# A lookup-and-interaction kernel: first one-hot table in two halves, its ids first in their queue, turns spread, layer two of tile 2 moved ahead of the last gram

## The edit

Four edits. (1) Table 0 is loaded in two halves of 4 chunks each, with a semaphore of its own for the first, and VectorE and TensorE work on it half by half: one-hots, rest and low of half 0, then of half 1; on TensorE three passes over 4 chunks twice, in the same bank. Its ids become the first DMA of ACT's queue, and `idx` moves from there to the front of SP's. (2) Turn (0, 6) moves from behind table 4 to behind table 5. (3) In tile 3 the order of turns becomes 0, 1, 2, 5, 3, 4 instead of 0, 1, 2, 3, 5, 4. (4) The few-turn of tiles 1 to 3 moves behind the last gram third, and in tile 3 layer two of tile 2 is ahead of the grams instead of behind them.

```diff
+HALF_COLS = CHUNKS * D // 2
-TURNS_AFTER = [[[1], [2, 3], [4, 5], [6]], [[1, 2], [3, 4], [5], []], [[1, 2], [3], [5], [4]]]
+TURNS_AFTER = [[[1], [2, 3], [4, 5], [6]], [[1, 2], [3, 4], [5], []], [[1, 2], [5], [3], [4]]]
-EARLY_TURNS = [[], [0], [1], [2, 3], [4, 5, 6], []]
+EARLY_TURNS = [[], [0], [1], [2, 3], [4, 5], [6]]
...
+        def half_of(half):
+            if half is None:
+                return range(CHUNKS), slice(0, 2 * HALF_COLS)
+            return range(half * CHUNKS // 2, (half + 1) * CHUNKS // 2), slice(half * HALF_COLS, (half + 1) * HALF_COLS)
+        def words_done(n, half):
+            return 1 if half == 0 else n + 2
+        def wait_table(eng, n, half):
+            if half == 0:
+                eng.wait_ge(hot_half_in, 16)
+            else:
+                eng.wait_ge(hot_in[n % RING], 16 * (n // RING + 1))
...
-            load_hot(sp, 0)
+            sp.dma_start(idx[:], ids).then_inc(idx_in, 16)
+            for half in range(2):
+                cols = slice(half * HALF_COLS, (half + 1) * HALF_COLS)
+                sp.dma_start(hot_tab[0][:, cols], hot_tables[0].rearrange("(p c) d -> p (c d)", c=CHUNKS)[:, cols]) \
+                    .then_inc(hot_half_in if half == 0 else hot_in[0], 16)
...
-            act.dma_start(idx[:], ids).then_inc(idx_in, 16)
             act.dma_start(hot_ids[:, 0, :], hot_ids_in[:, 0, :]).then_inc(ids_first_in, 16)
...
+                for half in ([0, 1] if n == 0 else [None]):
+                    prepare_part(n, samples, half)
+            def prepare_part(n, samples, half):
+                chunks, cols = half_of(half)
+                for k in chunks:
                     nc.vector.tensor_scalar(onehot[b][part, k, samples], ...)
-                nc.vector.tensor_tensor(hot_rest[b][part, :], tab, high, ALU.subtract).then_inc(rest_ready, 1)
-                dve.wait_ge(rest_ready, n + 1)
-                nc.vector.tensor_tensor(hot_low[b][part, :], hot_rest[b][part, :], mid, ...)
+                nc.vector.tensor_tensor(rest, tab, high, ALU.subtract).then_inc(rest_ready, 1)
+                dve.wait_ge(rest_ready, words_done(n, half))
+                nc.vector.tensor_tensor(hot_low[b][part, cols], rest, mid, ALU.subtract).then_inc(low_ready, 1)
...
-                for part in range(FEW_PARTS):
+                for part, g in enumerate([g for g in ORDER[t + 1] if g % 2]):
                     few_pairs(t + 1, part)
-                    empty_bank(dve, copy, fill_no[("turn", t + 1, 2 * part + 1)])
+                    empty_bank(dve, copy, fill_no[("turn", t + 1, g)])
...
-                    for which in range(3):
+                    passes = [(half, which) for half in ([0, 1] if n == 0 else [None]) for which in range(3)]
+                    for half, which in passes:
...
-                        for k in range(CHUNKS):
+                        for k in half_of(half)[0]:
...
             for t in range(TILES):
-                if t:
-                    turn_few(t)
+                if t == TILES - 1:
+                    layer2(t - 1)
                 for i in range(BATCHES):
                     gram(t, i)
-                    if t == 0 and i == FEW_AFTER:
+                    if i == FEW_AFTER:
                         turn_few(t)
                 if t == 0:
                     fill(last_hot)
                     pe.wait_ge(w1_in, 32)
-                else:
+                elif t < TILES - 1:
                     if t == 1:
                         pe.wait_ge(w2_in, 16)
                     layer2(t - 1)
```

More of the change, by code:

```diff
@@ L150, in build @@
         w3_in = sem("w3_in")
+        hot_half_in = sem("hot_half_in")
         hot_in = [sem(f"hot_in{i}") for i in range(RING)]
@@ L476, in prepare_table @@
                 part = slice(0, HOT_PARTS)
-                tab = hot_tab[n % RING][part, :]
                 if n >= 2:
@@ L481, in prepare_table @@
                 dve.wait_ge([ids_first_in, ids_next_in, ids_next_in, ids_rest_in][min(n, 3)], 16)
-                for k in range(CHUNKS):
+                for half in ([0, 1] if n == 0 else [None]):
+                    prepare_part(n, samples, half)
+            def prepare_part(n, samples, half):
+                b = n % 2
+                part = slice(0, HOT_PARTS)
+                chunks, cols = half_of(half)
+                for k in chunks:
                     nc.vector.tensor_scalar(onehot[b][part, k, samples], hot_ids[part, n, samples],
@@ L486, in prepare_table @@
                                             ALU.add, ALU.is_equal).then_inc(onehot_ready, 1)
-                dve.wait_ge(hot_in[n % RING], 16 * (n // RING + 1))
+                wait_table(dve, n, half)
+                tab, rest = hot_tab[n % RING][part, cols], hot_rest[b][part, cols]
                 high = tab.bitcast(BF16)[:, 1::2]
-                nc.vector.tensor_tensor(hot_rest[b][part, :], tab, high, ALU.subtract).then_inc(rest_ready, 1)
-                dve.wait_ge(rest_ready, n + 1)
-                mid = hot_rest[b][part, :].bitcast(BF16)[:, 1::2]
-                nc.vector.tensor_tensor(hot_low[b][part, :], hot_rest[b][part, :], mid,
-                                        ALU.subtract).then_inc(low_ready, 1)
+                nc.vector.tensor_tensor(rest, tab, high, ALU.subtract).then_inc(rest_ready, 1)
+                dve.wait_ge(rest_ready, words_done(n, half))
+                mid = rest.bitcast(BF16)[:, 1::2]
+                nc.vector.tensor_tensor(hot_low[b][part, cols], rest, mid, ALU.subtract).then_inc(low_ready, 1)
             dve.wait_ge(first_row_ready, 1)
@@ L543, in fill @@
                     words = [hot_tab[n % RING][part, :].bitcast(BF16), hot_rest[b][part, :].bitcast(BF16)]
-                    pe.wait_ge(hot_in[n % RING], 16 * (n // RING + 1))
-                    for which in range(3):
+                    passes = [(half, which) for half in ([0, 1] if n == 0 else [None]) for which in range(3)]
+                    for half, which in passes:
+                        if which == 0:
+                            wait_table(pe, n, half)
                         if which == 1:
-                            pe.wait_ge(rest_ready, n + 1)
+                            pe.wait_ge(rest_ready, words_done(n, half))
                         if which == 2:
-                            pe.wait_ge(low_ready, n + 1)
-                        for k in range(CHUNKS):
+                            pe.wait_ge(low_ready, words_done(n, half))
+                        for k in half_of(half)[0]:
                             if which == 0:
```

## The computation

```
e = stack([tbl_f[ids[:, f]] for f in range(26)], axis=1)          # 512 x 26 x 128
combined = concatenate([e, dense_x[:, None, :]], axis=1)          # 512 x 27 x 128
interact = einsum('bfd,bgd->bfg', combined, combined)
z = interact[:, triu_i, triu_j]                                   # 351 pairs, i < j
h = concatenate([z, dense_x], axis=1)                             # 512 x 479
h = maximum(h @ W1 + b1, 0)                                       # 512
h = maximum(h @ W2 + b2, 0)                                       # 256
y = h @ W3                                                        # 1
```

## The kernel as it stood

| what | value |
|---|---|
| three runs, us | 124.3, 124.02, 123.65 |
| profiled execution, us | 124.31 |
| its span in the trace, us | 122.5 |
| TensorE matmul / weight load busy, us | 112.3 / 88.1 |
| VectorE busy, us | 93.3 |
| ScalarE busy, us | 50.6 |
| GpSimd busy, us | 72.7 |
| data moved by DMA | 13.20 MB |
| mean granted clock of TensorE | 0.986 |

### Profiler output for the unedited kernel

One profiled execution on the slowest core, in us unless ns is written; L12 is line 12 of the kernel. 1 busy time (PEld: TensorE's weight loads), 2 busy tenths in 40 slices (PEclk: granted clock), 3 DMA queues, 4 the chain that ended last, 5 costly groups with the idle time before them and its releaser, 6 DMA issues. The chain is left out here.

```text
span 122.5 us, 2736 instructions
## 1 busy us (share of the span) xinstructions
PE 112.3 (92%) x794; PEld 88.1 (72%) x794; DVE 93.3 (76%) x377; ACT 50.6 (41%) x147; POOL 72.7 (59%) x80
## 2 busy tenths in 40 slices
PE   4758999999997999999999999999999969999990
PEld 4622445454643479977999899989997968998980
DVE  1079999999997995897799999980388995389312
ACT  4981323040605051892113793304488104387110
POOL 3488777777878878778778787787777700000000
PEclk9995999999999999999999999999999999999999
DMA  2899373645545418992222121121211200000000
GB/s 63 264 393 379 97 219 74 211 73 206 154 129 108 176 47 235 378 314 53 58 47 71 44 64 43 47 68 47 57 51 50 64 23 0 5 0 0 0 0 1
DMA packets 6398, 13.20 MB, mean 108 GB/s; under 512 B 2016, under 2 KB 3552, under 8 KB 6256
## 3 DMA queue, kind: packets, MB, share of 16 engines
q0 software_dynamic: 2336, 4.79, 15.6%
q1 hardware_dynamic: 3040, 5.44, 12.2%
q10 hardware_dynamic: 1008, 2.81, 7.8%
HBM read 13.03 MB, written 0.00 MB: 106 GB/s over the span
## 5 line engine op out<-in xcount | busy, mean ns | idle before, releaser
L306 POOL DMA_INDIRECT rows<-in_tbl_dram,idx x73 | 71.6, 981 | 24.2 <-issue 22.0
L408 DVE COPY PAIRS<-gram_ps 27x60 f32<-27x60 f32 (+1 forms) x96 | 24.3, 253 | 12.3 <-PE gram_ps L594 11.0
L351 ACT COPY XT<-turn_ps 128x512 f32<-128x512 f32 (+3 forms) x20 | 12.7, 647 | 42.2 <-PE turn_ps L557 25.4
L594 PE MATMUL gram_ps<-XT 128*123 128x80 f32 x256 | 28.5, 269 | 0.7 <-ACT XT L351 0.4
L594 PEld LDWEIGHTS gram_ps<-XT 128*123 128x123 f32 x256 | 27.9, 187 | 1.6 <-ACT XT L351 0.9
L351 ACT COPY PAIRS<-gram_ps 27x60 f32<-27x60 f32 (+1 forms) x96 | 23.4, 243 | 10.8 <-PE gram_ps L594 9.7
L484 DVE TENSOR_SCALAR onehot<-hot_ids,first_row 125x512 bf16<-125x512 int16 (+1 forms) x64 | 19.6, 378 | 5.8 <-DMA hot_ids<-in_hot_ids_dram 5.0
L433 DVE CUSTOM_DVE_ANT_0 few_prod<-rows 128x128 f32<-128x128 f32 x84 | 20.7, 290 | 0.8
L614 PE MATMUL h_ps<-PAIRS,W1P 128*128 128x128 f32 x130 | 16.9, 277 | 0.5 <-DVE PAIRS L408 0.5
L614 PEld LDWEIGHTS h_ps<-PAIRS,W1P 128*128 128x128 f32 x130 | 15.6, 192 | 0.9 <-ACT PAIRS L351 0.8
L557 PE MATMUL turn_ps<-onehot,hot_tab 125*128 125x512 bf16 (+3 forms) x64 | 13.4, 349 | 2.7 <-DVE onehot L484 2.0
(11 more groups left out here) (49 smaller groups left out, 75.6 us busy)
## 6 DMA issues: line engine op xcount, KB each, us to landing
hot_tab<-in_hot_dram ACTq DMA_DIRECT2D x5, 512.0 KB, 3.6
rows<-in_tbl_dram SPq DMA_DIRECT2D x128, 0.5 KB
hot_tab<-in_hot_dram SPq DMA_DIRECT2D x3, 512.0 KB, 8.0
W1P<-in_w_pairs_dram SPq DMA_DIRECT2D x1, 1280.0 KB
rows<-in_tbl_dram,idx POOLq DMA_INDIRECT x73
hot_ids<-in_hot_ids_dram SPq DMA_DIRECT2D x1, 640.0 KB, 8.1
W<-in_W_top_dram SPq DMA_DIRECT2D x1, 512.0 KB, 8.5
hot_ids<-in_hot_ids_dram SPq DMA_DIRECT2D x1, 256.0 KB, 5.7
```

The source lines that it names most:

```text
L306: pool.indirect_dma_start(rows[:, t, s, :], None, tables[f], bass.IndirectOffsetOnAxis(ap=idx[:, t, f:f + 1], axis=0)) \
L351: return nc.scalar.copy(dst, src)
L408: return nc.vector.tensor_copy(dst, src)
L594: last = nc.tensor.matmul(gram_ps[0:GRAM_ROWS, 2 * (i % 2) + q // fours, o:o + QUAD * NCOL], four.rearrange("d s f -> d (s f)")[:, 0:GRAM_ ...
```

## Expected

TensorE's path to the last gram was taken to set the end one for one. Gram start 103.28 - 2.2 - 0.83 + 1.88 = 102.1, gain 1.15: 124.31 becomes 123.2, less 0.3 for the median 122.9; range 121.9 to 124.4.

## Measured

The edit saved 0.85% of the run time.

The changed kernel takes 122.89 us (median of 20 runs, 122.3 to 124.96) against 123.85 of the kernel before on the same chip. The ratio is 0.9915, 95% interval 0.9891 to 0.9939: a small gain, clear of the spread. The profiled execution took 122.37 us, its span is 120.6 against 122.5.

A forecast was written before the change was run, and what follows sets the result against it.

The forecast's parts named there:

- Part 1: Start: ids of table 0 land earlier, table in halves; VectorE starts 2.9 us earlier, TensorE 3.9 ahead after table 2.
- (d): Rival, start: ids land no earlier, 123.1 (within the forecast's 0.60); if the split gives nothing, 124.1 (within a shared 0.17).
- The rule on queues: Start: DMA engines take turns between queues with work, so the ids gain by moving to the front of their queue.
- Part 2: Turn (0,6) behind table 5: TensorE's 0.71 us wait for ACT's copy goes; lead at most 4.4 until gram(0,0).
- Part 3: Tile 0's layer one: SP's issues come 0.9 us later, W1D lands at 54.9, TensorE waits; lead 2.0, bounds 1.0 and 3.0.
- Part 4: Tiles 2 and 3: few-turn saves 0.22 us, new turn order gains 0.83; turn (3,4) starts at 99.4.
- The cap I named second: Tiles 2 and 3: POOL's gathers limit TensorE's lead; the last gather lands at 99.4, less what POOL is earlier.
- T: Start of turn (3,4) on TensorE, 102.43 before; forecast 99.4 and not under about 98.9.
- Part 5: Layer two of tile 2 ahead of the last gram: gram 1.88 us later behind turn (3,4), cost bounds 1.6 and 2.0.
- (a): Rival, tile 0's layer one: W1D lands at 56, the gain is gone, 124.0; chance 0.17, shared with a start without gain.
- (b): Rival, last turn: a gather packet 2 us late puts turn (3,4) at 101.4, time 124.9; chance 0.10.
- (c): Rival, tail: 1.9 us of TensorE idle ahead of the last layer one lowers its clock, costing 1.6, 124.5; chance 0.13.

The follow-up runs named there:

- e2: Kernel before with only layer two of tile 2 moved ahead of the last gram: 127.2 us, 3.65 over before.
- e8: e2 with seven products of the identity, read by nobody, in TensorE's idle time ahead of the last layer one: 125.35 us, 1.0162 of before.
- e1: Changed kernel with layer two of tile 2 put back behind the last gram: 120.65 us, 0.9795 of before.
- e11: Changed kernel with seven products of the identity, read by nobody, in TensorE's idle time ahead of the last layer one: 122.88 us.
- e4: Kernel before with only the queues changed, idx first on SP, ids of table 0 first on ACT, table whole: 121.08 us, 0.982 of before.
- e5: e1 with table 0 loaded and worked on whole, idx and ids keeping their new places: 120.87 us, 0.9801 of before.
- e3: Changed kernel with the start as before (table 0 whole, idx ahead of the ids on ACT's queue): 124.13 us, 1.0059 of before.
- e7: e1 with POOL held up once by a scratch memset ahead of tile 2's gathers: 122.01 us, 0.9858 of before.
- e9: e1 with tile 3's turns in the old order, 3 ahead of 5: 121.44 us, 0.9808 of before.
- e6: e1 with the loads of W1P and W1D issued in the middle of the first half of the single rows: 120.63 us, 0.9787 of before.
- e10: e1 with the few-turn ahead of the grams again in tiles 1 to 3: 120.43 us, 0.9751 of before.

## Afterwards

### Why the prediction was right, step by step

The time was right to 0.01 us, and that is luck: two errors of 0.8 us cancel. The sum gave 123.2 for the profiled execution, which took 122.37; from there to the median I took 0.3 off, since the profiled execution of before was among its longer, while that of the changed kernel was among its shorter and the median lies 0.5 above it. What the sum was made against had its clock lowered at the start and a late packet at (3,3), which are 1.5 us of it (e2, e8); of the 45 executions of the kernel before beside e1 to e11, 24 lack the first, and no other trace shows the second.

**Part 1, ids and halves.** Right in mechanism and nearly in size: 3.45 for the first one-hot, 4.0 forecast; lead 3.9 after table 1, 3.9 forecast; the clock stayed. Too little was said of which half of the edit does it: e4 and e5 show that it is the queue order. With the whole table TensorE's second pass starts 1.4 us later (e4), but by the last pass of table 1 only 0.5 of that is left in e4, and nothing in e5. Nor was it said that 0.8 of the lead is the clock's fall, which not every execution has. The chance (d) that the ids don't land earlier was not borne out.

**The rule on queues.** The ids landed in 2.6 us instead of 5.6 once their queue held nothing ahead of them, the table's load starting 0.47 us later beside them (2.6 to 3.2 us with the new order in the changed kernel, e4 and e5, 5.5 and 5.6 with the old one in e3 and before). Taking turns between queues, as the Trainium skill has it (DMA: Bandwidth & Descriptors, Queues, rings and completion order), agrees with it; the runs don't show the turns themselves. Nor does any run separate the place in the queue from the later start of the table: that half of the mechanism stays argued.

**Part 2.** The wait of 0.71 us is gone and nothing took its place at that point; it was not tried alone. The lead at gram(0,0) was 4.8 (45.83 before, 41.03 in the changed kernel), where I had allowed 4.4 at most.

**Part 3, SP.** This term was mis-sized. W1D was issued 0.97 later than before, as forecast, but landed 6.2 us after its issue, at 52.9, not at 54.9. I took B1's landing (54.0), an upper bound for W1D's, for its time, and left nothing for a faster load. The lead behind W1 was 3.9 instead of 2.0. The 0.97 isn't a rule either: with the same new issues ahead of it W1D was issued at 45.59 in e1 and at 45.86 to 46.13 in e4, e5, e7 and e9 to e11, against 45.73 before.

**Part 4.** The cap I named second was the one that held: T was 98.44, 1.0 under the forecast and 0.5 under my floor. Two terms of it were wrong, in opposite directions. Gathers ended at 96.66 on POOL instead of 97.97; I had allowed 0.6, for idx. The earlier idx isn't the reason: the fifth gather starts at the same time in both. It is that one that took 1.76 us before and 0.94 after:

```profile
9.59 1.76 POOL L306 DMA_INDIRECT rows<-in_tbl_dram,idx  x1 [0.30 <-issue]
```

```profile
9.61 0.94 POOL L329 DMA_INDIRECT rows<-in_tbl_dram,idx  x1 [0.30 <-issue]
```

All four traces with the old start (before, e2, e3, e8) have this long gather of 1.75 or 1.76 us, none with the new start has it, so 0.8 us of POOL's lead comes from the start's new order too; why the gather was long isn't shown. The other 0.5 comes of single long gathers further on, which stand at other places in each trace. Against that, a gather is used 1.78 us after its end on POOL (96.66 to 98.44), 1.75 in e1 and 1.72 in e7, not 1.4: data stops moving 1.1 us after it, and from there to the turn it is 0.65 us, where I had added 0.2 for the notice without a row for it. Here e7 settles what sets T: with POOL 1.05 later it moves by 1.04, while W1 doesn't move it (e1, e6).

The order of tile 3's turns is worth 0.79 (forecast 0.83), and that agreement is luck. The wait that I counted on was the late packet's, which e2 and e3 don't have; the wait that the order does fill (1.38 us in e9) comes of TensorE being early. The few-turn is worth nothing (0.22 forecast, hidden by the gathers in e10).

**Part 5.** 2.18 instead of 1.88 from T to the gram by matmul starts, 2.16 against e1, outside my bounds of 1.6 to 2.0. I had counted to the gram's first weight load: in the changed kernel it starts at 101.26, 1.6 behind layer two's first as forecast, and the first matmul only at 101.47. That is 0.2 of the 0.3; the rest is that layer two starts 0.15 behind its first relu's end, where I had allowed 0.04. The stretch behind the gram kept its length, as said.

**Rivals.** (a) fell: the load came sooner. (b) did not show at the last turn. (c) did in e2, which leaves the few-turn ahead, and not in a way that e11 could cure in the changed kernel. In 5 of the 20 executions of the changed kernel the mean clock was 0.983 to 0.986 (median 124.2, the others 122.7), and where they fall stays open: no trace shows one. The waits ahead of turns (2,3) and (2,4), behind which it fell in e5, are the nearest candidate.

### What to carry to other kernels

A small load on which the first work waits belongs first in a queue of its own, ahead of the big ones: behind a second small load, with a big one already under way beside it, it landed 3 us later here, and moving one line won more than everything else together. A lead won early is worth what is left of it at the last engine that keeps its own pace, here POOL's 73 gathers: find that engine first, and ask of each further edit whether it moves that one. A sum made against one profile inherits that execution's accidents: look at a second trace of the same stretch before a wait in it is counted as something to win. Work that fills an engine's idle time costs nothing there; put on the path to the last interaction it costs its whole length and what it waits for.

### What the runs showed that I had not expected

- TensorE's clock falls in some executions and not in others of the same kernel, so one profile can mislead by more than the effect sought. Of the 17 executions of the kernel before that ran beside e1 to e4, 6 had a mean clock of 0.983 to 0.986 and a median of 123.8; the 11 others 123.2. The clock isn't all: beside e9 to e11 three of its executions at full clock took 122.95, and four with 0.998 to 0.999 took 124.3 to 124.7. What makes these 1.4 us longer wasn't found.
- Waits of 0.64 and 1.04 us ahead of the last layer one, with three dense products between, were followed by the clock's fall to 1.2 GHz in e2's trace, at a cost of 1.7 us; five of six executions were under 1.00, four of them at the 0.971 of that trace. With seven products of the identity in the idle time none of e8's six had 0.971.
- In e5 two waits of 0.76 and 0.98 us in the middle of the kernel were followed by about 3 us at the lower level, 1.5 us of time; the same waits in e1 and e6 were not.
- The rows of a gather can be late by 2 us: turn (3,3) of before started 3.7 us after its last gather's end on POOL, where 1.67 (e9) and 1.79 (e4) are usual. That something of it came late is inferred from the wait alone. It may be what separates some executions from others; that wasn't tried.
